# Two streams of a decayed-neighbour layer set two ticks apart, with the normalisation rearranged

### What does this kernel compute?

```python
h = jnp.maximum(_layernorm(x, axis=-1), 0.0)          # x: (4096, 64)
support = h @ weight                                   # (64, 64)
mask = (adj != 0).astype(support.dtype)                # (4096, 4096)
rank = jnp.cumsum(mask, axis=1)
deg = rank[:, -1:]
k = jnp.minimum(deg, 100.0)
pos = rank - (deg - k)
w = mask * jnp.where(pos > 0, 0.5 ** (k - pos), 0.0)
out = x + w @ support + bias
```

### Which lines change?

The second stream starts two ticks behind the first instead of six, and the first loads bring blocks of both streams by turns. The four normalisation sets use two accumulation banks by turns instead of one bank for the transposition and one for the product; the support product of a set is made in four quarters between the two halves of two entries; centring moves from GpSimd to VectorE. The finished sums are turned by transpositions against an identity into a 128-wide result whose two halves are added to x one after the other, instead of by a product with a matrix that adds the halves. The wait on the weights is left out for products two or more entries old, the products of the last ticks are flushed three steps at a time for the first stream, and the last copy of each stream's second half is made by VectorE.

```diff
-    DELAY = 6
-    NEAR = 4
+    DELAY = 2
+    NEAR = (5, 5)
     LAGS = (5, 6)
-    SLOTS = [lag + 2 for lag in LAGS]
+    FLUSH = 3
+    DEFER = 1
+    SLOTS = [lag + 1 + DEFER for lag in LAGS]
+    SUM_AT = (None, 0, 1, 3)
+    SQUARE_AT = (None, 1, 2, 4)
+    SQUARES_AT = (None, 1, 2, 4)
+    TURN_AT = (1, 5, 6, 8)
+    RECTIFY_AT = (2, 5, 6, 9)
+    OVERLAP_AT = (None, 4, 6, 9)
+    MULTIPLY_AT = (3, 6, 8, 11)
+    HIGH_AT = (5, 8, 9, 12)
+    LOW_AT = (5, 8, 9, 12)
...
             k, st, j = ENTRIES[i]
-            if st == 0 and k <= NEAR:
-                yield AT[0, j + 1]
-            if (st or k >= NEAR) and j + 2 < STEPS:
+            if k <= NEAR[st]:
+                yield AT[st, j + 1]
+            if k >= NEAR[st] and j + 2 < STEPS:
                 yield AT[st, j + 2]
-            if st == 0 and k in (DELAY - 2, DELAY - 1):
-                yield AT[1, k - DELAY + 2]
+            if k == DELAY - 1:
+                yield AT[1, 0]
+        PLACES = {nxt: place for place, nxt in enumerate([0] + [nxt for i in range(len(ENTRIES)) for nxt in following(i)])}
...
             for of in ((0, 1) if k >= STEPS else (st,)):
-                lag = max(1, LAGS[of] - max(0, k - STEPS + 1))
+                lag = LAGS[of] - (FLUSH if of == 0 else 1) * max(0, k - STEPS + 1)
                 to = min(k - of * DELAY - lag, STEPS - 1)
-                while made[of] <= to and not (made[of] == to and to % ALL == 0 and to > 0):
+                while made[of] <= to and not (0 < made[of] > to - DEFER and made[of] % ALL == 0):
...
+        def copy_of(st, g):
+            return xc[:, g].rearrange("p t d -> p (t d)") if st else scratch[:, g]
...
-        def sup_ps(n):
-            return acc_ps[:, 3, 0:n * D].rearrange("p (b d) -> p b d", d=D)
+        def sup_ps(e):
+            return acc_ps[:, 2 + e % 2].rearrange("p (b d) -> p b d", d=D)
...
             columns(0, 0, 1).then_inc(fine_landed[0], 16)
             columns(0, 1, 2).then_inc(fine_landed[1], 16)
+            load_x(2)
+            columns(1, 0, 1).then_inc(fine_landed[3], 16)
             columns(0, 2, 4).then_inc(fine_landed[2], 16)
-            load_x(2)
-            columns(1, 4, 6).then_inc(fine_landed[3], 16)
             load_x(1)
-            columns(1, 6, 8).then_inc(fine_landed[4], 16)
+            columns(1, 1, 2).then_inc(fine_landed[4], 16)
+            columns(1, 2, 4).then_inc(fine_landed[5], 16)
             load_x(0)
...
+            columns(2, 4, 6).then_inc(fine_landed[6], 16)
+            columns(3, 4, 6).then_inc(fine_landed[8], 16)
+            columns(2, 6, 8).then_inc(fine_landed[7], 16)
+            columns(3, 6, 8).then_inc(fine_landed[9], 16)
...
-            def centre(e):
...
-                for t in range(0, TILES, 2):
-                    pool.tensor_tensor(xc[:, e % 3, t:t + 2], x_sb[:, q, t:t + 2], per_row(stat[:, 1, e, t:t + 2], D),
-                                       ALU.subtract).then_inc(centred[e], 1)
...
+            def centre(e):
...
+                dve.scalar_tensor_tensor(xc[:, e % 3], per_row(stat[:, 0, e], D), -1.0 / D, x_sb[:, q], ALU.mult, ALU.add
+                                         ).then_inc(centred[e], 1)
...
-                act.copy(scratch[:, g], acc_ps[:, 2 * st + g]).then_inc(acc_copied[st][g], 1)
+                act.copy(copy_of(st, g), acc_ps[:, 2 * st + g]).then_inc(acc_copied[st][g], 1)
...
-                dve.tensor_tensor(tiles_of(q, g), acc_ps[:, 2 * st + g, 0:GT * D], tiles_of(q, g), ALU.add
-                                  ).then_inc(rows_summed[st][g], 1)
+                parts = acc_ps[:, 2 * st + g].rearrange("p (t h d) -> p t h d", h=2, d=D)
+                dve.tensor_tensor(tiles_of(q, g), parts[:, :, 0], tiles_of(q, g), ALU.add).then_inc(high_added[st][g], 1)
+                dve.wait_ge(high_added[st][g], s + 1)
+                dve.tensor_tensor(tiles_of(q, g), parts[:, :, 1], tiles_of(q, g), ALU.add).then_inc(rows_summed[st][g], 1)
+            def copy_last(st):
+                dve.wait_ge(product_done[st][1], 2)
+                dve.tensor_copy(copy_of(st, 1), acc_ps[:, 2 * st + 1]).then_inc(acc_copied[st][1], 1)
...
             def transpose_x(e):
-                if e:
-                    pe.wait_ge(ht_ready, 2 * e)
+                if e >= 2:
+                    pe.wait_ge(parts_ready, e - 1)
...
-                    end = pe.transpose(acc_ps[:, 2, t // 2 * P:(t // 2 + 1) * P],
+                    end = pe.transpose(acc_ps[:, 2 + e % 2, t // 2 * P:(t // 2 + 1) * P],
...
-            def multiply(e):
+            def multiply(e, piece):
...
-                for b in range(LB):
+                for b in range(2 * piece, 2 * piece + 2):
...
-                    pe.wait_ge(wts_ready, 2 * AT[st, j] + g + 1)
+                    if AT[st, j] >= i - 1:
+                        pe.wait_ge(wts_ready, 2 * AT[st, j] + g + 1)
...
             def turn(st, g, s):
-                pe.wait_ge(pair_ready, 1)
                 pe.wait_ge(acc_copied[st][g], s + 1)
                 for t in range(GT):
-                    end = pe.matmul(acc_ps[:, 2 * st + g, t * D:(t + 1) * D], scratch[:, g, t * P:(t + 1) * P], pair[:],
-                                    start=True, stop=True)
+                    end = pe.transpose(acc_ps[:, 2 * st + g, t * P:(t + 1) * P], copy_of(st, g)[:, t * P:(t + 1) * P], ident[:])
...
-            def norm_work(i):
+            def norm_work(i, g):
+                for e in range(SETS):
+                    if (i, g) == (TURN_AT[e], 1):
+                        transpose_x(e)
+                    if 0 <= i - MULTIPLY_AT[e] < 2:
+                        multiply(e, 2 * (i - MULTIPLY_AT[e]) + g)
...
-                if alone(k):
+                ahead = list(following(i))
+                if alone(k) or len(ahead) > 1:
+                    if k >= STEPS:
+                        products(i, 0)
+                        products(i, 1)
                     count(i, 0)
                     count(i, 1)
-                    for g in range(2):
-                        products(i, g)
...
-            for g in range(2):
-                products(len(ENTRIES), g)
+            products(len(ENTRIES), 0)
+            turn(0, 0, 1)
+            turn(0, 1, 1)
+            products(len(ENTRIES), 1)
             turn(1, 0, 1)
             turn(1, 1, 1)
```

More of the change, by code:

```diff
@@ L102, in decayed_neighbour_layer @@
         ident = sb("ident", [P, P], F32)
-        pair = sb("pair", [P, D], F32)
         ident_h = sb("ident_h", [P, P], BF16)
@@ L119, in decayed_neighbour_layer @@
         bias_landed = sem("bias_landed")
-        fine_landed = [sem(f"fine_landed{i}") for i in range(5)]
+        fine_landed = [sem(f"fine_landed{i}") for i in range(10)]
         adj_landed = [sem(f"adj_landed{i}") for i in range(BUFS)]
@@ L132, in decayed_neighbour_layer @@
         cnt_tail_ready = sem("cnt_tail_ready")
-        pair_ready = sem("pair_ready")
         w_ready = sem("w_ready")
         x_summed = sem("x_summed")
-        mean_ready = sem("mean_ready")
         centred = [sem(f"centred{e}") for e in range(SETS)]
@@ L156, in decayed_neighbour_layer @@
         x_biased = sem("x_biased")
+        high_added = [[sem(f"high_added{st}{g}") for g in range(2)] for st in range(2)]
         rows_summed = [[sem(f"rows_summed{st}{g}") for g in range(2)] for st in range(2)]
@@ L194, in tiles_of @@
         def tiles_of(q, g):
-            return x_sb[:, q, g * GT:(g + 1) * GT].rearrange("p t d -> p (t d)")
+            return x_sb[:, q, g * GT:(g + 1) * GT]
+        def copy_of(st, g):
+            return xc[:, g].rearrange("p t d -> p (t d)") if st else scratch[:, g]
         def first_block(e):
@@ L240, in _ @@
             columns(0, 1, 2).then_inc(fine_landed[1], 16)
+            load_x(2)
+            columns(1, 0, 1).then_inc(fine_landed[3], 16)
             columns(0, 2, 4).then_inc(fine_landed[2], 16)
-            load_x(2)
-            columns(1, 4, 6).then_inc(fine_landed[3], 16)
             load_x(1)
-            columns(1, 6, 8).then_inc(fine_landed[4], 16)
+            columns(1, 1, 2).then_inc(fine_landed[4], 16)
+            columns(1, 2, 4).then_inc(fine_landed[5], 16)
             load_x(0)
             sp_.dma_start(bias_sb[:], bias.rearrange("(a d) -> a d", a=1).broadcast_to([P, D])).then_inc(bias_landed, 16)
+            columns(2, 4, 6).then_inc(fine_landed[6], 16)
+            columns(3, 4, 6).then_inc(fine_landed[8], 16)
+            columns(2, 6, 8).then_inc(fine_landed[7], 16)
+            columns(3, 6, 8).then_inc(fine_landed[9], 16)
             stored = []
[L249 to L256, removed]
+            for i in range(BUFS, len(CHUNK_ORDER)):
+                free = last_entry(*CHUNK_ORDER[i - BUFS])
+                for row, at in LAST.items():
+                    if at + 4 <= free and row not in stored:
+                        store(*row)
+                        stored.append(row)
+                sp_.wait_ge(tr_done, PLACES[free] + 1)
                 c = CHUNK_ORDER[i][2]
```

(129 more changed lines are left out.)

### What does the profiler show before the change?

How to read it: one execution, slowest core, us unless ns; L and a number is a source line. 1 busy time by engine, 2 the same in 40 slices (tenths; PEclk the granted TensorE clock), 3 DMA queues, 4 the chain that set the end, 5 groups by cost and what they waited for, 6 DMA issues and landing times.

```text
span 236.3 us, 4697 instructions
## 1 busy us (share of the span) xinstructions
PE 215.8 (91%) x1707; PEld 139.1 (59%) x1739; DVE 184.5 (78%) x303; ACT 192.2 (81%) x290; POOL 33.9 (14%) x80
## 2 busy tenths in 40 slices
PE   7558778887999999999999999999989999997985
PEld 3337546655666565666656766576646566655763
DVE  6454866865889999899799869978979999885652
ACT  3463388796899999999999899979979999995461
POOL 4614289990000000000000000000000000000000
PEclk9875799999999999999999999999999999999998
DMA  6999999953989999998998999919999999600002
GB/s 202 351 354 388 385 389 385 351 216 99 325 293 384 352 389 380 392 345 315 393 348 292 343 330 368 387 43 346 386 387 386 389 391 392 224 0 3 0 0 92
DMA packets 38021, 69.68 MB, mean 295 GB/s; under 512 B 2032, under 2 KB 33008, under 8 KB 38000
## 3 DMA queue, kind: packets, MB, share of 16 engines
q1 hardware_dynamic: 37552, 68.96, 80.8%
q10 hardware_dynamic: 448, 0.43, 0.6%
HBM read 68.34 MB, written 1.05 MB: 294 GB/s over the span
## 4 chain that ended last, share of the span: by engine, by line
PE 64%; DMA 13%; ACT 10%; SPq 5%; issue 3%; DVE 3%; another core or an unknown queue 1%; DVEq 0%; ACTq 0%
PE acc_ps L628 22%; PE tr_ps L599 21%; PE cnt_ps L615 18%; DMA adj_sb<-in_adj 13%; ACT wts L370 6%; SPq L236 3%; PE acc_ps L575 2%; SPq L225 2%; PE acc_ps L638 2%; ACT h_t L388 1%; DVE mask_t L462 1%; ACT scratch L416 1%; ACT sp L395 1%; DVE mask_t L444 1%
## 5 line engine op out<-in xcount | busy, mean ns | idle before, releaser
L370 ACT ACTIVATE wts<-cnt_ps,offset 128x512 fp32r<-128x512 f32 x264 | 179.4, 688 | 35.3 <-PE cnt_ps L615 25.6
L628 PE MATMUL acc_ps<-wts,sp 128*128 128x512 f32 x264 | 142.0, 557 | 2.0 <-DVE sp L481 1.0
L599 PE MATMUL tr_ps<-ident_h,adj_sb 128*128 128x128 bf16 x1056 | 104.5, 226 | 3.9 <-DMA adj_sb<-in_adj 2.3
L599 PEld LDWEIGHTS tr_ps<-ident_h,adj_sb 128*128 128x128 bf16 x1056 | 63.9, 101 | 69.5 <-issue 42.0
L462 DVE TENSOR_SCALAR mask_t<-wts 1x1024 bf16<-1x1024 int32 x114 | 78.8, 691 | 28.8 <-ACT wts L370 21.1
L444 DVE TENSOR_SCALAR mask_t<-tr_ps 128x1024 bf16<-128x1024 bf16 x128 | 86.2, 674 | 10.6 <-PE tr_ps L599 10.5
L615 PE MATMUL cnt_ps<-mask_t,cnt_rest 128*128 128x512 bf16 x219 | 83.6, 386 | 9.0 <-DVE mask_t L458 4.4
L628 PEld LDWEIGHTS acc_ps<-wts,sp 128*128 128x128 f32 x264 | 50.0, 190 | 5.5 <-DVE sp L477 1.5
L615 PEld LDWEIGHTS cnt_ps<-mask_t,cnt_rest 128*128 128x128 bf16 x248 | 24.5, 100 | 13.6 <-DVE mask_t L458 5.8
L458 DVE TENSOR_SCALAR mask_t<-wts 1x512 bf16<-1x512 int32 x20 | 8.0, 416 | 3.3 <-ACT wts L370 2.9
L575 PE MATMUL acc_ps<-w_sb,h_t 128*128 128x64 f32 x64 | 9.5, 312 | 0.0
(11 more groups left out here) (57 smaller groups left out, 48.9 us busy)
## 6 DMA issues: line engine op xcount, KB each, us to landing
adj_sb<-in_adj SPq DMA_DIRECT2D x26, 2036.0 KB, 10.2
adj_sb<-in_adj SPq DMA_DIRECT2D x4, 2160.0 KB, 11.6
adj_sb<-in_adj SPq DMA_DIRECT2D x2, 1016.0 KB, 9.1
adj_sb<-in_adj SPq DMA_DIRECT2D x1, 1020.0 KB, 8.4
x_sb<-in_x SPq DMA_DIRECT2D x3, 256.0 KB, 8.5
out_x<-x_sb SPq DMA_DIRECT2D x3, 256.0 KB, 2.2
adj_sb<-in_adj SPq DMA_DIRECT2D x1, 512.0 KB, 4.2
adj_sb<-in_adj SPq DMA_DIRECT2D x1, 508.0 KB, 6.1
```

The lines of the kernel that those rows point to most:

```text
L370: act.activation(wts[st][:, j % SLOTS[st], group(g)], cnt_ps[:, g], ACT.Exp, bias=offset[:, kind:kind + 1], scale=LN2).then_inc(wts_ready, 1)
L599: end = pe.transpose(tr_ps[st][:, t * P:(t + 1) * P], words[:, :, 1], ident_h[:])
L628: end = pe.matmul(acc_ps[:, 2 * st + g], sp[:, BLOCKS - n], wts[st][:, j % SLOTS[st], group(g)], start=n == 0, stop=True, skip_group_check ...
```

### How fast was the old version?

| | before |
|---|---|
| median of three runs | 239.47 us (238.95 to 239.55) |
| profiled execution | 238.76 us, its span 236.3 us |
| PE busy | 215.8 us (91%) |
| ACT busy | 192.2 us (81%) |
| DVE busy | 184.5 us (78%) |
| DMA | 69.68 MB, mean 295 GB/s |
| encodes (L370) | 264, 688 ns each |

### What was predicted before the run?

ScalarE and TensorE were taken as full in the long middle, so only losses at the ends and turns could shrink: 4 + 0.5 + 3 + 7 is 14.5 us, less 1 for handovers, so 226 us, range 218 to 234.

### Faster or slower?

Run time went down by 1.3%.

The changed kernel takes 236.38 us (median of four runs, 235.66 to 237.89) against 239.51 us beside it: a ratio of 0.9866 (95% interval 0.9831 to 0.9902), a gain of 3.1 us. The forecast was 226 us, with a range from 218 to 234 us: the direction held, the size did not. The profiled execution took 236.43 us, its span is 234.7 us. A median is taken over all runs of a kernel, a ratio from its fast runs alone (a run over 1.5% above the fastest of its kernel is left out), so the two can differ a little.

The account below looks back on a forecast made before the run.

Parts of the forecast that it names:

- handovers between row groups: Where both streams' handovers now come close together: 1 us taken off the summed gain.
- The middle: 60 to 200 us, ScalarE and TensorE full: encodes cannot be shortened, but three earlier turns give perhaps 3 us.
- The shorter turns: Transpositions of finished sums: the three turns before the final one give perhaps 3 us on a full PE.
- The start: Up to 60 us: early blocks of both streams and normalisation on fewer entries bring 24 entries instead of 19, 7 us.
- The entries alone at the end: Last six entries of the second stream: four become paired and save about 1 us each, 4 us.
- The close: After the last encodes: final turn falls from 1.98 to 0.9 us, one more addition of 0.42 takes back half; 0.5 us.
- the forecast's own counter-argument: At the start: crowded normalisation holds up count, encode and carry, slow clock lasts longer; costs 15 us, 241 us; slower 0.08.

### Why the forecast of 226 us was too low

By the medians the changed kernel gained 3.1 us (239.51 to 236.38). By the traces of one execution of each kernel, whose spans differ by 1.6 us, the gain is the end's and the start's: four entries of the second stream that ran alone at the end now run beside one of the first, worth 4.6 us, and by entry 20 the start is 2.3 us ahead. Three quarters of that is lost again: 3.3 us in the middle, where a load of the adjacency was held up behind a store, and 1.9 us at the close. The forecast had added 7 us at the start, 4 us at the end, 3 us for shorter turns (the transpositions of finished sums) in the middle and 0.5 us at the close, less 1 us for handovers between row groups, 13.5 us in all.

- **The middle: wrong sign, and the largest part of the miss** (3.3 us lost where the forecast, handovers taken off, had 2 us gained). The step said that a full TensorE would turn shorter turns into 3 us, and put 1 us down for the two streams' row groups ending close together. But at the change of row groups TensorE is not full: it waits. SyncE's queue held the store of a finished row group ahead of the next load of the adjacency, and the store waited for its sums. Two loads went out right behind it, at 151.91 and 152.49 us, though their buffers had been free since 144.83 and 149.76; the second landed only at 166.63, and TensorE's matmuls stood for 2.4 us, with the clock at 1.2 GHz for 3.4 us behind that. Moving this store and the one of the first stream (139.60 us) some entries later in the queue shows it: the two loads right behind them went out 4.4 and 7.1 us earlier against the work, no wait on the adjacency was left, the entries 84 to 96 took 16.8 us instead of 20.9, and the kernel took 233.66 us (0.9717 of before, where the change alone is 0.9866). From entry 20 to 124 it took 150.5 us, where the kernel before took 151.3 and the change alone 154.6. Of the 4.1 us that the move gave, 2.5 are the wait (entries 88 to 92: 8.2 us, then 5.7) and 1.6 the slow clock (92 to 96: 7.1 us, then 5.6). The hold-up is older than the change: the kernel before gained 1.1 us by the same move (0.9953). There the ends of the two row groups lie 15 entries apart; the store held the first load behind it for 6.2 us and the second, for which TensorE waits, for 0.8. In the changed kernel they lie seven apart, with 7.1 and 2.7 us.

- **The shorter turns gave nothing that shows in the middle.** With the stores out of the way the entries 64 to 100 took 54.9 us in the changed kernel and 54.7 in the one before, where 36 entries at 1.41 us are 50.7. Both lose some 4 us at the change of row groups, whatever a turn costs; the chain there shows ScalarE's copies and VectorE's additions between the encodes, and no run takes them apart.

- **The start: right about the early blocks, wrong about the normalisation, and three times too large.** The step expected 24 instead of 19 entries by 60 us, as the second stream's blocks come early and the normalisation falls on fewer entries. The blocks did come early: the first wait for them ended at 22.18 instead of 30.50 us. But the second stream's sums use the same two accumulation banks as the normalisation, so with a delay of two the program does the last of the four sets at entry 12 (before, at entry 17). Entries 4 to 12 took 22.8 us (20.9 before), where 11.3 is the steady pace; entry 12 came 3.1 us later than before, and only entries 12 to 20 made that good (12.3 us, 17.7 before). About 21 entries were done by 60 us (42 half encodes, where before had 39). So the forecast's own counter-argument, that the crowded normalisation holds up the chain, was true in part; the slow clock, its other half, took 13.6 us of the first 50 in both kernels. The support products are a part of it: with every second product left out entry 16 came 1.8 us earlier, in one trace. With seven of eight left out the kernel took 233.68 us (0.9733 of before), but that run's trace has its gain in the middle and a start 1.4 us later, with the clock slow for twice as long, so what all the products cost stays open. What the rest is was not separated; transpositions, copies, the slow clock and the waits of the sets for a free bank all stand on the chain there.

- **The entries alone at the end: right, by the traces.** Four entries more found a partner; 4.0 us were forecast, and from entry 124 to the last encode the lead grew by 4.6 us.

- **The close: wrong sign.** The step took the turn's 1.1 us less one addition of 0.42 (0.7 us, written as 0.5) and nothing else. With two ticks of delay the first stream's copies, turns and additions fall into the close as well, ahead of the second stream's: 7.3 us from the last encode to the end instead of 5.4. This is read from the chain; no run takes the first stream's work out of the close. With the second addition left out for the last row groups the time stayed (236.17 us), and the chain then ran through TensorE's turns and products, nearly as late as VectorE's additions had been.

### What carries over to other kernels?

A queue that issues loads and stores in the order of the program, as SyncE's does here, should have no wait in it that a load does not need: ask of each store ahead of a load when its data will be ready, above all where row groups end. The Trainium skill, page Perfetto Trace Analysis, section DMA Optimizations, advises considering one DMA-capable engine for inputs and another for outputs, above all where there are loops or control flow. No run here issues the stores from another engine; taking two stores out of the loads' way by their place in the one queue lowered the changed kernel's ratio from 0.9866 to 0.9717. A time won at the start is worth what the next stretch lets through, so a forecast by terms should follow the lead from entry to entry to the end; and when two streams are moved closer, look for the work that the distance had kept apart: shared banks, the ends of row groups, and the close.

### What did the runs show of the hardware?

TensorE's granted clock fell in the middle of a kernel that was otherwise at 2.4 GHz from 30 us on: PE was busy for 2.60 of the 5.00 us up to 167 us, and from 167 to 171 us the clock was 0.57 of full speed, after which it came back; the entries 92 to 96 took 7.1 us, where they took 5.6 with later stores and the clock at 1.00. In the kernel before, a shorter wait at the change of row groups (PE busy for 3.99 of the 5.00 us up to 173 us) left the clock at 1.00. At the start the time spent at 1.2 GHz differed from run to run, 13.6 us in the changed kernel's trace and 17.0 in that with later stores, though the two programs do the same there; from entry 20 on that trace was 2.0 us later. A load of 2036 KB that was issued 0.6 us behind another landed after 14.1 us; where the other had gone out 4.9 us before, it took 9.1 us.
